# Attention: the scores' lead grows from two pairs to three, the maxima are turned one step later

**Trace summary.** How to read it: one execution, slowest core, us unless ns; L and a number is a source line. 1 busy time by engine, 2 the same in 40 slices (tenths; PEclk the granted TensorE clock), 3 DMA queues, 4 the chain that set the end, 5 groups by cost and what they waited for, 6 DMA issues and landing times. The chain is left out here.

```text
span 2127.9 us, 33710 instructions
## 1 busy us (share of the span) xinstructions
PE 1796.1 (84%) x12659; PEld 906.2 (43%) x12659; DVE 1222.3 (57%) x2376; ACT 860.9 (40%) x1466; POOL 330.2 (16%) x770
## 2 busy tenths in 40 slices
PE   6799999966877887769998687999379999599996
PEld 3344444422333334435554433444245555255554
DVE  3433333347998995467885411112747887288883
ACT  2122222245222212336776132333127777167773
POOL 0011111110000000033222011121014223033231
PEclk8799999977998997779999689999669999799998
DMA  5250000000000000113111353000023111121111
GB/s 180 39 119 1 0 0 0 1 0 0 0 0 0 0 0 0 50 55 98 64 61 48 107 110 41 0 0 0 9 73 102 62 62 54 55 68 65 61 64 56
DMA packets 85109, 91.09 MB, mean 43 GB/s; under 512 B 10410, under 2 KB 64044, under 8 KB 84052
## 3 DMA queue, kind: packets, MB, share of 16 engines
q1 hardware_dynamic: 84948, 88.94, 14.6%
HBM read 64.61 MB, written 23.72 MB: 42 GB/s over the span
## 5 line engine op out<-in xcount | busy, mean ns | idle before, releaser
L1103 ACT ACTIVATE att_prob<-att_scoresT 128x512 f32<-128x512 f32 x864 | 474.5, 596 | 228.1 <-PE att_scoresT L1046 214.0
L1137 DVE CUSTOM_DVE_ANT_0 att_masked_row<-att_wide,mask 128x640 bf16<-128x640 f32 (+3 forms) x384 | 392.7, 1023 | 90.8 <-PE att_wide L1029 90.2
L1046 PE MATMUL att_scoresT<-a_qs,a_ks 128*128 128x128 bf16 (+3 forms) x1824 | 330.5, 270 | 19.1 <-DMA a_qs<-att_rows_m 11.8
L392 PE MATMUL moe_down<-moe_hid,m_moe_down 128*128 128x512 f32 x512 | 261.8, 598 | 0.0
L1061 PE MATMUL att_out<-att_prob,att_vh 128*9 128x128 f32 x6912 | 225.4, 274 | 2.9 <-ACT att_prob L1103 2.9
L1137 DVE CUSTOM_DVE_ANT_0 att_masked_row<-att_narrow,mask 128x128 bf16<-128x128 f32 (+3 forms) x384 | 187.2, 487 | 66.7 <-PE att_narrow L1029 66.7
L445 DVE TENSOR_TENSOR moe_hid<-moe_relu,moe_up 128x512 f32<-128x512 f32 x128 | 87.9, 687 | 224.4 <-ACT moe_relu L413 224.4
L1029 PE MATMUL att_wide<-a_ks,a_qs 125*128 125x512 bf16 (+3 forms) x768 | 208.8, 354 | 0.0
L1046 PEld LDWEIGHTS att_scoresT<-a_qs,a_ks 128*128 128x128 bf16 x1824 | 135.8, 98 | 155.1 <-ACT att_prob L1103 47.8
L1061 PEld LDWEIGHTS att_out<-att_prob,att_vh 128*9 128x9 f32 x6912 | 169.9, 90 | 33.6 <-issue 20.3
L458 POOL TENSOR_TENSOR x<-x,moe_wout 128x512 f32<-128x512 f32 x64 | 83.9, 1311 | 644.8 <-DVE moe_wout L427 373.1
(11 more groups left out here) (279 smaller groups left out, 1968.3 us busy)
## 6 DMA issues: line engine op xcount, KB each, us to landing
moe_comb<-comb SPq DMA_DIRECT2D x16, 1024.0 KB, 25.0
a_qs<-q_parts SPq DMA_DIRECT2D x96, 144.0 KB
a_ks<-k_parts SPq DMA_DIRECT2D x96, 144.0 KB
ctx<-att_ctx SPq DMA_DIRECT2D x96, 128.0 KB, 4.2
k_parts<-a_k_parts SPq DMA_DIRECT2D x20, 256.0 KB, 3.7
q_parts<-a_q_parts SPq DMA_DIRECT2D x18, 256.0 KB, 3.2
m_moe_up<-in_moe_up SPq DMA_DIRECT2D x2, 2048.0 KB, 10.0
m_moe_down<-in_moe_down SPq DMA_DIRECT2D x2, 2048.0 KB, 14.5
```

Of the source, the lines that this page charges most:

```text
L392: ins = nc.tensor.matmul(down[:, e % 2, :], w_down[:, k * P:(k + 1) * P], hid[:, k % (2 + LAG), :], start=c == 0, stop=c == FC - 1)
L1046: last = nc.tensor.matmul(st[:, n % 2, t * P:(t + q1 - q0) * P], ks[u % BUFS][:, kt * P:(kt + 1) * P], qs[u % BUFS][:, q0 * P:q1 * P], sta ...
L1103: nc.scalar.activation(prob[:, n % SLOTS, :], st[:, n % 2, :], ACT.Exp).then_inc(exp_done, 1)
L1137: nc.vector.tensor_tensor_reduce(masked_row[:, n % ROWS, 0:(qt + 1) * P], ps[:, 0:(qt + 1) * P], mask[:, SEQ - (qt + 1) * P:SEQ], -1.0, FL ...
```

**Starting point.**

| | before |
|---|---|
| median of 3 runs | 2130.89 us (2120.09 to 2133.6) |
| profiled execution | 2129.67 us, span 2127.9 us |
| mean granted TensorE clock | 0.909 |
| TensorE matmul busy | 1796.1 us (84%) |
| VectorE busy | 1222.3 us (57%) |
| ScalarE busy | 860.9 us (40%) |
| GpSimd busy | 330.2 us (16%) |

**Reference program.**

```python
scores = jnp.einsum('bthd,bshd->bhts', q, k) * scale      # layer 2 also subtracts slopes * rel
scores = jnp.where(mask, scores, -jnp.inf)                # causal
attn = jax.nn.softmax(scores, axis=-1)
ctx = jnp.einsum('bhts,bshd->bthd', attn, v)
```

**Patch.** The scores start two pairs ahead as before. During the first eight pairs the step that had no row of scores (step 8) gets one too, so the lead grows by one row per pair, to three pairs. The maxima are turned at step 3 instead of step 2: still those of the next pair while the lead grows, those of the next two pairs in the ninth, and from then on those of the pair after the next. The turned rows have two places in PSUM, and VectorE copies them behind the row maximum of step 2, ahead of that of step 3. There are six query and key stacks instead of four; the value buffers stay at four. The offset arithmetic on semaphores and addresses is written without it; the order of work is otherwise the same.

```diff
-BUFS = 4
+BUFS = 6
+VBUFS = 4
...
-    AHEAD = 2
-    STEP = 8
+    START = 2
+    GROW = 8
...
+    def lead(n):
+
+
+        u, g = divmod(n, NG)
+        if u < GROW:
+            k = START * QT + n
+        elif g < QT:
+            k = (START + 1 + u) * QT + g
+        else:
+            return None
+        return k if k < PAIRS * QT else None
+
+    def scored(u):
+
+        return min((START * QT + (u + 1) * NG) // QT if u < GROW else u + START + 2, PAIRS)
+
+    def turns(u):
+
+        return range(u + 1 if u <= GROW else u + 2, min(u + 2 if u < GROW else u + 3, PAIRS))
...
-        turned_max = out[:, CTX_COLS:CTX_COLS + P // 2].bitcast(BF16)
+        turned_max = [out[:, CTX_COLS + i * P // 2:CTX_COLS + (i + 1) * P // 2].bitcast(BF16) for i in range(2)]
...
             for u in range(BUFS):
-                load(0, u)
...
+                load(u)
+            max_rows(0)
+            for u in range(PAIRS):
+                for w in turns(u):
+                    max_rows(w)
...
+                if u + BUFS < PAIRS:
+                    sp.wait_ge(scoreT_done, (u + 1) * NG)
+                    load(u + BUFS)
+                store(u)
...
-                if u + AHEAD < PAIRS:
-                    split_max(u + AHEAD)
+                for w in range(scored(u - 1) if u else START, scored(u)):
+                    split_max(w)
...
-                    pe.wait_ge(rows_done, base + min(u + 2, STEP + more))
...
+                    pe.wait_ge(rows_done, min(u + 2 if u < GROW else u + 3, PAIRS))
...
+            for n in range(PAIRS * NG):
+                u, g = divmod(n, NG)
+                if g == 3:
+                    for w in turns(u):
+                        turn_max(w, u)
+                if lead(n) is not None:
+                    scores(*divmod(lead(n), QT))
+                if n + LAG < PAIRS * NG:
+                    scoresT(*divmod(n + LAG, NG))
+                if g + 1 in BURST_AT:
+                    pv(u, BURST_AT.index(g + 1))
...
+            for n in range(PAIRS * NG):
+                u, g = divmod(n, NG)
+                if lead(n) is not None:
+                    row_max(*divmod(lead(n), QT))
+                if g == 2:
+                    for w in turns(u):
+                        take_rows(w)
```

More of the change, by code:

```diff
@@ L881, in attention_stage @@
         parts, rows_m = s.sb("parts", [P, 2, P], BF16), s.sb("rows_m", [3 * QT, 2, P], BF16)
-        prob, vh, ctx = s.sb("prob", [P, SLOTS, CH]), s.sb("vh", [P, BUFS, VW]), s.sb("ctx", [P, 2, CTX_COLS])
+        prob, vh, ctx = s.sb("prob", [P, SLOTS, CH]), s.sb("vh", [P, VBUFS, VW]), s.sb("ctx", [P, 2, CTX_COLS])
         stack_in = [s.sem(f"stack_in{i}") for i in range(BUFS)]
@@ L893, in attention_stage, with load @@
         n_in = 16 * (2 + (alibi_q is not None))
-        turned_max = out[:, CTX_COLS:CTX_COLS + P // 2].bitcast(BF16)
+        turned_max = [out[:, CTX_COLS + i * P // 2:CTX_COLS + (i + 1) * P // 2].bitcast(BF16) for i in range(2)]
         block = s.block()
[L897 to L902, removed]
         @block.sync
         def _(sp):
-            def load(base, u):
-                at = base * HD + u * HD
+            def load(u):
                 sp.dma_start(qs[u % BUFS][0:QROWS, :],
-                             q_dram[bass.ds(at * 3, 3 * HD), :].unsqueeze(0).to_broadcast([3, 3 * HD, SEQ])
+                             q_dram[u * 3 * HD:(u + 1) * 3 * HD, :].unsqueeze(0).to_broadcast([3, 3 * HD, SEQ])
                              ).then_inc(stack_in[u % BUFS], 16)
-                k = k_dram[bass.ds(at * KPARTS, 3 * HD), :]
+                k = k_dram[u * KPARTS * HD:u * KPARTS * HD + 3 * HD, :]
                 sp.dma_start(ks[u % BUFS][0:QROWS, :],
@@ L917, in load, with max_rows @@
                     sp.dma_start(qs[u % BUFS][QROWS:rows, :],
-                                 alibi_q[bass.ds(base * ALIBI + u * ALIBI, ALIBI), :]).then_inc(stack_in[u % BUFS], 16)
-            def max_rows(base, u):
-                sp.wait_ge(rows_done, base + u + 1)
+                                 alibi_q[u * ALIBI:(u + 1) * ALIBI, :]).then_inc(stack_in[u % BUFS], 16)
+            def max_rows(u):
+                sp.wait_ge(rows_done, u + 1)
                 sp.dma_start(qs[u % BUFS][MAX_ROW:P, :].rearrange("r (q t) -> r q t", t=P),
@@ L924, in max_rows, with store @@
                              rows_m[:, u % 2, :]).then_inc(row_in[u % BUFS], 16)
[L926 to L945, removed]
+            def store(u):
+                sp.wait_ge(ctx_done, u + 1)
+                sp.dma_start(ctx_dram[u * P:(u + 1) * P, :], ctx[:, u % 2, :]).then_inc(ctx_stored[u % 2], 16)
@@ L947, in _ @@
             sp.wait_ge(stored, n_stored)
             for u in range(BUFS):
-                load(0, u)
[L950 to L953, removed]
+                load(u)
[3 more added lines that the diff above has]
+                    max_rows(w)
+                for n, x in enumerate(late):
+                    if u == 2 * n + 3:
+                        sp.wait_ge(late_split, n + 1)
+                        x.store(sp, 1, late_stored)
+                if u + BUFS == HEADS and late:
+                    sp.wait_ge(late_stored, n_late)
+                if u + BUFS < PAIRS:
+                    sp.wait_ge(scoreT_done, (u + 1) * NG)
+                    load(u + BUFS)
+                store(u)
@@ L954, in _ @@
             for i in range(2):
-                sp.wait_ge(ctx_stored[i], PAIRS // 2 * 16 + 16)
+                sp.wait_ge(ctx_stored[i], PAIRS // 2 * 16)
         @block.gpsimd
@@ L959, in _, with mask_diagonal @@
             step = Steps(pool, pool_step)
-            def mask(u, g):
-                pool.wait_ge(exp_done, u * NG + g + 1 + 2)
+            def mask_diagonal(u, g):
+                pool.wait_ge(exp_done, u * NG + g + 1)
                 tile = prob[:, (u * NG + g) % SLOTS, :].rearrange("p (t q) -> p t q", q=P)
@@ L968, in take_v @@
             def take_v(u):
-                if u >= BUFS:
-                    pool.wait_ge(pv_done, BURSTS * (u - BUFS + 1) + 4)
-                nc.gpsimd.tensor_copy(vh[:, u % BUFS, :], v_tok[:, u // HEADS, u % HEADS, :, :]).then_inc(v_taken, 1)
+                if u >= VBUFS:
+                    pool.wait_ge(pv_done, BURSTS * (u - VBUFS + 1))
+                nc.gpsimd.tensor_copy(vh[:, u % VBUFS, :], v_tok[:, u // HEADS, u % HEADS, :, :]).then_inc(v_taken, 1)
             def split_max(u):
@@ L996, in _ @@
             pool.wait_ge(cleared, 2)
-            split_max(0)
-            split_max(1)
+            for u in range(START):
+                split_max(u)
             for u in range(PAIRS):
-                mask(u, 0)
-                mask(u, 1)
+                mask_diagonal(u, 0)
+                mask_diagonal(u, 1)
                 if u + 1 < PAIRS:
@@ L1013, in _, with scores @@
             pe.wait_ge(cleared, 2)
-            def scores(base, it, u, g):
+            def scores(u, g):
                 n, qt = u * QT + g, ORDER[g]
@@ L1019, in scores @@
                 if g == 0:
-                    pe.wait_ge(stack_in[u % BUFS], it * (STEP // BUFS * n_in) + (u // BUFS + 1) * n_in)
+                    pe.wait_ge(stack_in[u % BUFS], (u // BUFS + 1) * n_in)
                 if g % 2 == 0 and n >= 2:
-                    pe.wait_ge(max_done, base * QT + n - 1)
+                    pe.wait_ge(max_done, n - 1)
                 if g % 2 and n >= 4:
-                    pe.wait_ge(max_done, base * QT + n - 3)
+                    pe.wait_ge(max_done, n - 3)
                 width = (qt + 1) * P
@@ L1030, in scores, with turn_max, scoresT @@
                 last.then_inc(score_done, 1)
-            def turn_max(base, u):
-                pe.wait_ge(parts_done, base + u + 1)
+            def turn_max(w, u):
+                pe.wait_ge(parts_done, w + 1)
                 if u:
-                    pe.wait_ge(ctx_done, base + u)
-                nc.tensor.transpose(turned_max, parts[:, u % 2, :], ident_b).then_inc(turned, 1)
-            def scoresT(base, it, u, g):
+                    pe.wait_ge(ctx_done, u)
+                if w:
+                    pe.wait_ge(rows_done, w)
+                nc.tensor.transpose(turned_max[w % 2], parts[:, w % 2, :], ident_b).then_inc(turned, 1)
+            def scoresT(u, g):
                 n = u * NG + g
                 if g == 0:
-                    pe.wait_ge(row_in[u % BUFS], it * (STEP // BUFS * 16) + (u // BUFS + 1) * 16)
-                pe.wait_ge(exp_done, base * NG + n + 1)
+                    pe.wait_ge(row_in[u % BUFS], (u // BUFS + 1) * 16)
+                if n >= 2:
+                    pe.wait_ge(exp_done, n - 1)
                 t = 0
@@ L1049, in scoresT, with pv @@
                 last.then_inc(scoreT_done, 1)
-            def pv(base, u, k, more):
-                pe.wait_ge(exp_done, base * NG + u * NG + FIRST[k + 1] + 2)
+            def pv(u, k):
+                pe.wait_ge(exp_done, u * NG + FIRST[k + 1])
                 if k == 0:
```

(72 more changed lines are left out.)

**Predicted.** TensorE was taken to set the pace in the steady attention stage, busy 48.45 of 50 us. Gains of 24 us less 11 us of costs gave near 2118, put at 2114 us as waits behind may shrink; range 2094 to 2133.

**Outcome.** The edit cost 2.4% of the run time.

The changed kernel took 2179.43 us (2170.5 to 2183.38, 4 runs) against 2126.76 us (2120.09 to 2133.6) before: a ratio of 1.0242, 95% interval 1.0192 to 1.0291. It is slower by 2.4%, where 2114 us had been forecast.

The account below looks back on a forecast made before the run.

Parts of the forecast that it names:

- the opening: Start of each attention stage: six stacks instead of four loaded ahead of the first rows, allowed 2 us, 6 in all.
- The gain: Steady pairs: turning a step later saves 29 us at most, rows a pair earlier 7; two thirds counted, 24 us.
- the split of the maxima: Turn of the maxima waits for GpSimd's split: 8.3 us over 17 pairs, estimated 0.3 us really lost a pair.
- the rows: First scoresT group waits for the rows' transfer: 9.4 us over 18 pairs, estimated 0.1 us really lost a pair.
- The growth: Eight growing pairs per stage carry a ninth row of scores, 0.43 us each: 3.4 us per stage.
- the credit of 1.8 us: Stage end: one more pair runs without scores, in 5.3 us instead of 7.14, set against the growth.
- strongest way to the other side: Hidden waits give back only 5 us; opening transfers cost 5 us a stage, growth 5: about 2146 us. Slower by over 1%: 0.11.

**Why the prediction was wrong.**

The forecast was 2114 us, slightly faster; measured was 2179.43 us, ratio 1.0242. The main cause is shown: two more query and key stacks put slow transfers ahead of the first work of the attention stages. With the six stacks alone, in the old order of work, the kernel took 2168.39 us, 1.0201 of before. With the first pair's maxima rows sent ahead of the last two stacks' loads, and the query constants of those two stacks set by VectorE instead of transferred, the changed kernel took 2130.88 us, 1.0021 of before.

**The step that failed: the opening was allowed 2 us a stage.** The prediction counted six stacks' loads ahead of the first rows, but took 6 us in all for it, and did not count the stacks' constants. The loads cost 24.0 us: from the first score to the first exponential 20.6 to 20.9 us instead of 12.7 in each of three stages. With the first rows sent ahead of the last two loads, and no other edit, it took 12.5 to 12.9 us in the one run made. A stack's two loads, each of 72 rows of 2 KB, are 295 KB together; at the 74 to 77 GB/s of that stretch this is 3.9 us by estimate, and two stacks 7.8 us, near the 7.9 to 8.1 us measured. No row stood behind the 2 us; the trace of before already showed these loads moving at 75 to 79 GB/s and a DMA share of 0.20 to 0.21 in the opening.

**A step left out: the constants.** Each query stack gets 53 constant rows of 2 KB in the qkv stage, ahead of the stores of keys and queries. They went at 25 GB/s on a share of 0.06: 108 KB in 4.3 us each, worked out from that rate, so 8.7 us for two; from the first matmul of that stage (keys, queries and values) to the first score it took 43 us instead of 33.3 and 35.6, 17.2 us over two layers. Writing the constants of the last two stacks behind the stores changed nothing (43.7 and 43.2 us), since the qkv stage waits for them at its end; setting the query ones by VectorE brought 34.7 and 34.2 us. The Trainium skill, "DMA: Bandwidth & Descriptors", section "Why a DMA increments its semaphore by 16 and not by 1", says that a copy is spread over the largest number of engines up to 16 that divides the slowest dimension of both its sides. By that rule 53 rows go to one engine and 56 (the key constants) to 14. The trace agrees on the first, with a share of 0.06 while the query constants go out; no run shows the number 14, but the key constants cost next to nothing when only the others were taken away. The Trainium skill, "DMA: Bandwidth & Descriptors", section "Rules for kernel authors", says that an outermost dimension of fewer than 16, such as a leading broadcast of c copies, confines the whole transfer to at most c engines. The loads are led by a dimension of three, and the trace agrees: their share was 0.19 to 0.20, near three sixteenths.

**The gain: right in kind, too large.** That the waits for the split of the maxima and for the rows would go was right: after, neither is left in the steady part. The prediction put their cost at 0.3 and 0.1 us a pair and credited 24 us, 24/96 = 0.25 us a pair. On the matmuls themselves the two waits of before were 2.5 and 1.6 us over 20 pairs, 0.2 us a pair; the larger figures, 0.89 us a pair (17.7 us over 20 pairs), were waits of the weight loads, which can pass while matmuls run. Most pairs went from 7.14 to 7.02 us; from the 9th pair's context copy to the 29th's the three stages gained 9.2 us, 0.15 us a pair, and to the last, the stage's end included, 11.1 us. After, the weight loads of the transposed scores wait 0.61 us a pair for the exponentials (8.5 us over 14) instead of 0.38, and 0.37 us for their own issue. So some 0.6 of the 0.89 us came back under other names.

**The growth: right in kind, too small.** While the lead grows, in the first eight pairs of a stage, each pair carries a ninth row of scores. This was priced at 0.43 us a pair, 3.4 us a stage. Against the run with six stacks in the old order, context 0 to 8 grew by 5.0, 5.8 and 4.9 us (context n is ScalarE's copy of the context of pair n). Turning the maxima at the old step in these pairs did not lower it in the one run made (66.5, 64.7 and 63.1 us against 65.8, 65.0 and 62.5). The trace names a wait that the price left out: in these pairs the narrow rows of scores wait 1.8, 1.3 and 2.0 us a stage for VectorE's row maxima, and with six stacks in the old order no such wait is listed; no run took it away, so that it is the whole of the other 1.5 to 2.4 us is not shown. The stretch from the first exponential to the end of context 0 took 1.2 to 1.7 us more than before. Most of that goes with the clock: the mean granted TensorE clock there was 0.74, 0.78 and 0.75 instead of 0.84, 0.85 and 0.86, and in the first stage 113 matmuls were busy for 9.94 us where 112 had taken 8.83. TensorE had stood idle for some 9 us just ahead of each of these stretches, before for 0.4 to 0.8; but with the six stacks in the old order, behind idle times as long, the clock was 0.75, 0.84 and 0.80, so why it was lower stays open. At the end of a stage three pairs without scores take 6.58, 6.58 and 6.25 us. The prediction had 5.3 us for such a pair, from a count of instructions in 8 us; the two pairs without scores of before had taken 6.65 and 6.25 us, and the credit of 1.8 us was about 0.6. Taken together, growth, end and steady part nearly cancel: 1.0021 of before with the opening transfers out of the way. So the longer lead gave no gain even without them.

**The range.** As its strongest way to the other side the prediction named opening transfers of 5 us a stage and waits that give little back, about 2146 us. The mechanism was right; the openings cost 41 us, not 15, and this alone left the range of 2094 to 2133 us.

**What to carry to other kernels.**

A deeper prefetch pays its fill at the start of every stage: count what each more buffer transfers ahead of the first result, constants included, at the DMA share and rate that the trace shows for that very transfer, times the stages that open so. Issue what the first result needs before the loads that only later pairs need; this order alone was worth 8 us a stage here. And set against a longer lead the work of building it up: here the growing pairs took back what the steady ones gained. And a wait that a trace names is to be read at the matmuls, not at the weight loads (here 0.2 us a pair against 0.89), and is worth what stays when the wait right behind it has grown.

**What the runs showed of the hardware.**

- Transfers of 2 KB rows differed by twelve times in rate: 53 constant rows went at 25 GB/s (share 0.06), stack loads led by a dimension of three at 74 to 77 GB/s (0.19 to 0.20), stores at 300 GB/s (0.96).
- A slow transfer held up a stage from behind as well: with the constants queued after the stores, the qkv stage still ended with stretches of 0.07 DMA share and no engine at work.
